# The router's bias as a one-row product, the two largest read in PSUM, and eps added by GpSimd

## What was changed

The bias is no longer added by VectorE: TensorE adds it with a second product into the same PSUM columns, a row of ones (1 x 128) times one row of the bias (1 x 8), and VectorE's max and max_index read PSUM. GpSimd adds eps to the variance, after it has negated the mean. Two memsets of one column (held) ahead of bn_stats and bn_aggr are left out. GpSimd sets the row of ones at the start. From step 20 on TensorE waits for max_index of the step before, where it waited for the bias addition. The other lines of the diff are counts of the start's semaphore, names and buffers.

```diff
                     s = (v0 - 5) % SLOTS
                     pool.wait_ge(mv2_ready, v - 4)
                     g.tensor_scalar(nmean2[s][:], mv2[s][:, 0:1], -1.0, 1.0, ALU.mult, ALU.mult).then_inc(nmean2_ready, 1)
+                    g.tensor_scalar(veps2[s][:], mv2[s][:, 1:2], EPS_IN, 1.0, ALU.add, ALU.mult).then_inc(veps2_ready, 1)
                     pool.wait_ge(veps2_ready, v - 4)
                     g.tensor_tensor(rstd2[s][:], veps2[s][:], half[:, 0:1], ALU.pow).then_inc(nmean2_ready, 1)
                     pool.wait_ge(nmean2_ready, 2 * v - 8)
...
             def largest_two(t):
-                dve.wait_ge(logits_ready, t + 1)
-                v_.max(top[:, t, :], logits[:, t, :]).then_inc(top_ready, 1)
+
+                v_.max(top[:, t, :], psV[:, 400:400 + EXPERTS]).then_inc(top_ready, 1)
                 dve.wait_ge(top_ready, t + 1)
-                v_.max_index(top_i[:, t, :], top[:, t, :], logits[:, t, :]).then_inc(top_i_ready, 1)
+                v_.max_index(top_i[:, t, :], top[:, t, :], psV[:, 400:400 + EXPERTS]).then_inc(top_i_ready, 1)
...
-                if runs(v0, 6, steady):
-                    if v0 == 6:
-                        dve.wait_ge(row_in, 16)
-                        dve.wait_ge(col_in, 16)
-                    t = bass.ds(v - 6, 1)
-                    v_.tensor_tensor(logits[:, t, :].rearrange("p a e -> p (a e)"), psV[:, 400:400 + EXPERTS],
-                                     r_b, ALU.add).then_inc(logits_ready, 1)
                 if runs(v0, 4, steady):
                     s4, t = (v0 - 4) % SLOTS, bass.ds(v - 4, 1)
 
                     dve.wait_ge(out_done, v - 3)
-                    v_.memset(held[:], 0.0)
                     v_.bn_stats(raw2[s4][:], x1[:, t, :].rearrange("p a d -> p (a d)")).then_inc(raw2_done, 1)
                     dve.wait_ge(raw2_done, v - 3)
-                    v_.memset(held[:], 0.0)
                     v_.bn_aggr(mv2[s4][:], raw2[s4][:]).then_inc(mv2_ready, 1)
-                    dve.wait_ge(mv2_ready, v - 3)
-                    v_.tensor_scalar(veps2[s4][:], mv2[s4][:, 1:2], EPS_IN, None, ALU.add).then_inc(veps2_ready, 1)
...
                     chunk_stats(v0 + 1)
                 if v == 6:
+                    dve.wait_ge(row_in, 16)
+                    dve.wait_ge(col_in, 16)
                     v_.tensor_copy(before16, col_sb[:, P + EXPERTS:2 * P + EXPERTS]).then_inc(consts_ready, 1)
...
                     if v0 == 6:
                         pe.wait_ge(col_in, 16)
+                        pe.wait_ge(row_in, 16)
                     pe.wait_ge(attT_sb, v - 3)
                     if v0 > 19:
-                        pe.wait_ge(logits_ready, v - 6)
+                        pe.wait_ge(top_i_ready, v - 6)
                         pe.wait_ge(placed_ready, BATCH_NO[v - 1] + 1)
-                    last = t_.matmul(psV[:, 400:400 + EXPERTS], cols_sb[s][:, 1, :], r_w, start=True, stop=True)
+                    t_.matmul(psV[:, 400:400 + EXPERTS], cols_sb[s][:, 1, :], r_w, start=True, stop=False)
+                    last = t_.matmul(psV[:, 400:400 + EXPERTS], one_row[:], r_b[0:1], start=False, stop=True)
                 if v0 >= 3:
                     last.then_inc(pv_ps, 1)
```

More of the change, by code:

```diff
@@ L108, in xattn_moe_kernel @@
         xrow = sb("xrow", [P, PAIRS, 2, ROW])
-        logits = sb("logits", [P, PAIRS, EXPERTS])
         top = sb("top", [P, PAIRS, 8])
@@ L152, in xattn_moe_kernel @@
         nmr2 = [sb(f"nmr2_{i}", [P, 1]) for i in range(SLOTS)]
-        held = sb("held", [P, 1])
+        one_row = sb("one_row", [1, P])
         raw2 = [sb(f"raw2_{i}", [P, 6]) for i in range(SLOTS)]
@@ L230, in xattn_moe_kernel @@
         x2_kept = sem("x2_kept")
-        logits_ready = sem("logits_ready")
         blank_ready = sem("blank_ready")
@@ L315, in _ @@
             g.memset(half[:], -0.5).then_inc(pool_const, 1)
+            g.memset(one_row[:], 1.0).then_inc(pool_const, 1)
             for i in range(SLOTS):
@@ L318, in _ @@
                 g.memset(nmax[i][:], 0.0).then_inc(pool_const, 1)
-            pool.wait_ge(pool_const, 1 + 2 * SLOTS)
+            pool.wait_ge(pool_const, 2 + 2 * SLOTS)
             for i in range(SLOTS):
                 g.memset(k_stack[i][96:P], 1.0).then_inc(pool_const, 1)
-            pool.wait_ge(pool_const, 1 + 3 * SLOTS)
+            pool.wait_ge(pool_const, 2 + 3 * SLOTS)
             for i in range(SLOTS):
@@ L325, in _ @@
                     g.memset(vbd[i][64 * b:64 * b + 64, b, :, 16:17], 1.0).then_inc(pool_const, 1)
-            pool.wait_ge(pool_const, 1 + 5 * SLOTS)
+            pool.wait_ge(pool_const, 2 + 5 * SLOTS)
             def rstd_of(c):
@@ L547, in step @@
                     choose(BATCH_NO[v], BATCHES[v])
-            dve.wait_ge(pool_const, 1 + 5 * SLOTS)
+            dve.wait_ge(pool_const, 2 + 5 * SLOTS)
             steps(dve, step)
@@ L558, in _ @@
             a.dma_start(bo_row[:], bo.to_broadcast([P, D])).then_inc(c_in, 16)
-            act.wait_ge(pool_const, 1)
+            act.wait_ge(pool_const, 2)
             a.activation(act_warm[:], half[:, 0:1], ACT.Exp)
@@ L562, in _ @@
             act.wait_ge(const_ready, 11)
-            act.wait_ge(pool_const, 1 + 5 * SLOTS)
+            act.wait_ge(pool_const, 2 + 5 * SLOTS)
             def stacks(v, v0):
```

## The program it belongs to

```python
x = x + cross_attention(layernorm(x, eps=1e-5), ctx)      # 2048 tokens x 128
h = layernorm(x, eps=1e-5)
logits = h @ router_w.T + router_b                        # 2048 x 8
topk_vals, topk_idx = top_k(logits, 2)
w = softmax(topk_vals)
y = sum over the two experts e of w * (gelu(h @ w1[e].T + b1[e]) @ w2[e].T + b2[e])
x = x + layernorm(y + h, eps=1e-12)
```

## The kernel as it stood

| | |
|---|---|
| median of 3 runs | 276.96 us |
| profiled execution, its own time | 276.28 us |
| its span in the profile | 274.5 us |
| TensorE busy | 204.1 us (74%) |
| VectorE (DVE) busy | 183.2 us (67%) |
| ScalarE (ACT) busy | 146.4 us (53%) |
| GpSimd (POOL) busy | 134.3 us (49%) |
| mean granted TensorE clock | 0.901 |
| chain that ended last, by engine | PE 40%, DVE 28%, ACT 10%, issue 8%, POOL 6%, DMA 5% |

### One profiled run, no edit

One profiled execution on the slowest core, in us unless ns is written; L12 is line 12 of the kernel. 1 busy time (PEld: TensorE's weight loads), 2 busy tenths in 40 slices (PEclk: granted clock), 3 DMA queues, 4 the chain that ended last, 5 costly groups with the idle time before them and its releaser, 6 DMA issues.

```text
span 274.5 us, 7153 instructions
## 1 busy us (share of the span) xinstructions
PE 204.1 (74%) x1937; PEld 166.4 (61%) x1953; DVE 183.2 (67%) x819; ACT 146.4 (53%) x433; POOL 134.3 (49%) x225
## 2 busy tenths in 40 slices
PE   6675999999988888987545489999999989990000
PEld 1454777777777777765432178878787878780000
DVE  3469788899999989987546755555555555530794
ACT  2262677888876676553322055555555556540671
POOL 7456625544477855574557204443535353442290
PEclk9686899999999999999955979999999999997555
DMA  5755965555122400010001121121211112202713
GB/s 144 213 207 205 381 249 202 204 203 204 48 69 69 126 22 20 22 40 19 22 20 52 37 50 58 50 71 54 61 59 58 58 58 57 59 31 79 256 38 115
DMA packets 21034, 27.36 MB, mean 100 GB/s; under 512 B 2848, under 2 KB 16416, under 8 KB 19984
## 3 DMA queue, kind: packets, MB, share of 16 engines
q1 hardware_dynamic: 18448, 22.23, 24.7%
q0 software_dynamic: 2272, 4.67, 5.1%
q10 hardware_dynamic: 288, 0.14, 0.3%
HBM read 12.40 MB, written 14.63 MB: 98 GB/s over the span
## 4 chain that ended last, share of the span: by engine, by line
PE 40%; DVE 28%; ACT 10%; issue 8%; POOL 6%; DMA 5%; SPq 1%; POOLq 0%; DVEq 0%; ACTq 0%
DVE qbd L498 6%; PE psT L1205 5%; PE psRk L1205 5%; PE psRq L1205 5%; PE psS L1192 3%; PE psV L739 3%; DVE kbd L504 3%; PE psS L1194 2%; PE psA L1179 2%; PE psS L1193 2%; DMA y_rows<-y,dst 2%; ACT q_stack L609 2%; DVE nmax L472 2%; POOL rstd L386 2%; ACT xrow L599 2%
## 5 line engine op out<-in xcount | busy, mean ns | idle before, releaser
L960 POOL DMA_INDIRECT y_rows<-y,dst x39 | 37.3, 958 | 59.6 <-DVE y L1061 58.0
L1148 ACT ACTIVATE h<-psS,b_now 128x128 f32<-128x128 f32 x104 | 29.7, 368 | 30.7 <-PE psS L1194 28.4
L739 PE MATMUL psV<-vbd,pT_all 128*128 128x136 f32 (+3 forms) x256 | 34.3, 278 | 4.6 <-DVE att L485 4.5
L372 POOL DMA_INDIRECT slot_rows<-xrow,pos x32 | 32.1, 1004 | 9.3 <-issue 9.3
L739 PEld LDWEIGHTS psV<-vbd,pT_all 128*128 128x128 f32 x256 | 31.5, 190 | 7.1 <-issue 4.7
L472 DVE TENSOR_REDUCE nmax<-psS 128x8 f16<-128x512 f32 x32 | 21.8, 681 | 7.0 <-PE psS L654 6.5
L498 DVE TENSOR_SCALAR qbd<-q_stack,cst 128x512 f16<-128x512 f16 x64 | 22.3, 410 | 2.9 <-ACT q_stack L609 2.6
L595 ACT ACTIVATE pT_all<-psT 128x1024 f32<-128x1024 f32 x16 | 16.4, 1023 | 14.7 <-PE psT L719 14.7
L384 POOL TENSOR_SCALAR nmean<-mv 128x1 f32<-128x1 f32 x16 | 3.1, 196 | 39.6 <-DVE mv L533 39.6
L1192 PE MATMUL psS<-xg_hi,w_hi 128*128 128x128 f16 x104 | 21.5, 230 | 0.2
L1194 PE MATMUL psS<-xg_hi,w_lo 128*128 128x128 f16 x104 | 21.3, 227 | 0.0
(11 more groups left out here) (173 smaller groups left out, 606.8 us busy)
## 6 DMA issues: line engine op xcount, KB each, us to landing
slot_rows<-blank SPq DMA_DIRECT2D x8, 1032.0 KB, 5.1
w_raw<-w_ffn SPq DMA_DIRECT2D x16, 256.0 KB, 2.9
xg_row<-slot_rows SPq DMA_DIRECT2D x39, 64.5 KB, 1.8
w_raw<-y_rows SPq DMA_DIRECT2D x4, 512.0 KB, 5.7
x_sb<-x_rows SPq DMA_DIRECT2D x4, 256.0 KB, 3.4
ctx<-ctxT SPq DMA_DIRECT2D x16, 64.0 KB, 2.0
row_sb<-rows SPq DMA_DIRECT2D x1, 827.5 KB, 5.4
out<-x SPq DMA_DIRECT2D x3, 256.0 KB, 2.3
```

What stands on the lines that cost most here:

```text
L372: g.indirect_dma_start(slot_rows, bass.IndirectOffsetOnAxis(pos[:, t, i:i + 1], 0), xrow[:, t, i, :], None).then_inc(rows_out, 16)
L739: last = t_.matmul(psV[:, P + 34 * hp:P + 34 * upto].rearrange("p (h b c) -> p b h c", b=2, c=17), pT[s3][:, hp // 2, P * (hp % 2):P * (hp ...
L960: g.indirect_dma_start(y_rows, bass.IndirectOffsetOnAxis(dst[u % GROUP][:], 0), y[u % 3][:], None).then_inc(y_out[u % 3], 16)
L1148: last = a.activation(h[r][:, P * c:P * c + P], psH[r][:, P * c:P * c + P], ACT.Gelu, bias=b1_now[r][:, c:c + 1])
```

## Measured

Change in run time: +1.9%.

The kernel after takes 282.0 us (median of 4 runs, 281.66 to 282.24), where the kernel before took 276.92 us beside it (275.84 to 277.18): 1.019 times as long, interval 1.016 to 1.022. The profiled execution took 281.66 us, its span is 279.6 us; before it was 276.28 us and 274.5 us.

A forecast was written before the change was run, and what follows sets the result against it. The prediction took a once-per-step circle of waits through VectorE, GpSimd and ScalarE to bound much of the attention loop, VectorE and TensorE the rest. Sum: 276.96 + 2.3 + 0.26 - 0.5 = 279.0 us, range 277.0 to 280.6.

The forecast's parts named there:

- the pace-setting circle: Attention loop, 39 to 64 and 80 to 115 us: waits circle VectorE, GpSimd, ScalarE once per step; eps joins GpSimd's part.
- VectorE gains nothing there from losing the bias addition: Same circle, x to mv: 0.52 us with or without the bias addition, so removing it gives nothing back.
- +0.26 us per pass: GpSimd between negated mean and power: eps costs 0.19 us plus 0.07 us of waiting by the power.
- 9 passes: Attention loop: the chain passes GpSimd's power in 9 steps, each paying 0.26 us for eps, 2.3 us together.
- I count these as even: At 66 us and from 116 us: VectorE sheds 0.1 to 0.2 us a step, TensorE's product adds about 0.15 us.
- 0.5 us for the memsets: VectorE in the circle: leaving out two memsets saves 0 to 0.06 us per pass, up to 0.5 us.
- 0.26 us for GpSimd's last pass before the closing scatters: End of the attention loop: eps delays GpSimd's last pass once more, adding 0.26 us.
- The rival that VectorE is the real limit: Attention loop: each of 16 steps gets 0.15 us shorter, giving 274.6 us; faster by over 0.5% got 0.12.

## Review

### Why the prediction was wrong

The forecast was 279.0 us with a range of 277.0 to 280.6, slower; the kernel took 282.0 us, 5.1 us more than before instead of 2.1. The side was right, and so was the mechanism of eps on the pace-setting circle; its price per step, the number of steps and the price of the one-row product were too small.

**The cause.** Two parts of the change slow the kernel, and both do it by lengthening a chain of short operations, not by filling an engine. With eps alone moved to GpSimd the kernel took 280.04 us (+3.1); with eps left on VectorE and all the rest of the change it took 279.68 us (+2.7); with the one-row product also left out, 276.38 us (-0.5). Put on top of the other part, each is worth 2.2 to 2.3 us: 282.0 against 279.78 us with the bias back on VectorE and no second product, and against 279.68 us with eps back. Reading PSUM and leaving out the two memsets are no part of it: the kernel that took 276.38 us does both. It adds no bias at all, and its last two steps are 0.2 us shorter than before the change, just what VectorE's bias addition took there.

**Right: eps on GpSimd lies on the pace-setting circle, and VectorE gains nothing there from losing the bias addition.** The circle runs once per step through VectorE's residual addition x and its mean and variance (mv), GpSimd's negated mean, power and their product, ScalarE's copies and VectorE again. The steps from 39 us on went from 6.72 to 7.09 us, and from x to mv the chain needs 0.51 us after the change and 0.52 us before.

**Wrong: "+0.26 us per pass", the price of eps on GpSimd in one step.** It measured 0.36 us. The forecast counted the operation (0.19 us) and the wait behind it (0.07), but not that GpSimd leaves a gap of 0.08 us between the negated mean and eps, though neither reads the other. Before the change the power had started right at the end of the mean, and I took that for GpSimd's pace between any two operations. The run with eps ahead of the mean shows that this gap-free start belongs to the power behind an operation it doesn't depend on: the step fell to 6.95 us and the kernel to 280.88 us. The Trainium skill (GPSIMD Engine Reference, Elementwise — side-by-side cycle accounting) tells of a dispatch cost for each GpSimd instruction. The trace agrees in kind: an operation on one column costs 0.19 us and a gap beside it.

**Wrong: "9 passes", the number of steps that pay for eps.** The chain of waits showed the circle in 9 steps and other work between 66 and 80 us. But before the change the step from 66.14 to 72.84 us took 6.70 us, against 6.71 us for the step ahead of it, which the chain put on the circle:

```profile
66.14 0.18 DVE L533 BATCH_NORM_AGGREGATE mv<-raw 128x2 f32<-128x6 f32 x1
72.84 0.18 DVE L533 BATCH_NORM_AGGREGATE mv<-raw 128x2 f32<-128x6 f32 x1
```

So two paths were tied there and the chain named one of them. All 11 steps between the first and the twelfth mv got longer, by 4.35 us together and 0.40 us each. By 9 x 0.26 the forecast had 2.3 us.

**Wrong: "I count these as even", for the closing steps (from the twelfth mv to the last max).** The forecast set VectorE's lost work (0.1 to 0.2 us a step) against about 0.15 us a step for the second product. The closing steps did come out near even (31.60 us before, 31.36 after), but by luck, from two terms that were both far larger. The one-row product makes the signal to VectorE 0.31 us later per step at full clock and 0.54 us later in each of the two last steps at half clock. With eps on VectorE it costs 1.99 us there in all (32.96 us with it, 30.97 without): 0.31 us in each of three steps, 1.05 us in the stretch with the two last ones, and nothing in the step between, where the granted clock fell at 141 us in the kernel with the product and at 139 us in the one without. With eps on GpSimd it costs 1.48 us (31.36 against 29.88). The forecast priced it by the queue time of the 128-row product ahead of it; what counts is how much later the last product of the group ends. The Trainium skill (TensorE: Matmul & The Clock Gate, LDWEIGHTS (loading the stationary operand)) says that a weight load is priced by its columns and not by its rows. The trace agrees: the load of 1 x 128 ones took 0.29 us for its two passes, that of 128 x 128 took 0.30 us.

**Missed: what gives it back.** With eps alone moved the closing steps got 2.17 us shorter (31.60 to 29.43). The steps that took 6.84, 6.83 and 6.42 us took 6.42, 6.35 and 5.91, the next one 4.53 instead of 5.43, and the rest 0.14 us more. Three things in the timelines make them shorter. The first is the slot that eps itself left on VectorE, 0.17 us a step with its gap. The second is a coincidence on VectorE. Before the change, the small addition "both" and GpSimd's x_res (the residual with a bias, 128x128) start within 0.01 us of each other in steps 16 and 17, as here:

```profile
130.52 0.46 POOL L352 TENSOR_TENSOR x_res<-x_sb,bvo 128x128 f32<-128x128 f32 x1
130.53 0.47 DVE L66 TENSOR_TENSOR both<-chosen 128x8 f16<-128x8 f32 x1
```

With the changed kernel GpSimd comes to x_res later, and they don't meet:

```profile
128.18 0.17 DVE L66 TENSOR_TENSOR both<-chosen 128x8 f16<-128x8 f32 x1
128.91 0.46 POOL L351 TENSOR_TENSOR x_res<-x_sb,bvo 128x128 f32<-128x128 f32 x1
```

The addition takes 0.17 us instead of 0.47, on the path that sets the step there. It meets x_res in all four kernels with eps on VectorE (0.46 to 0.47 us), and in none of the four with eps on GpSimd (0.17 to 0.20 us), which is what delays x_res. The Trainium skill (SBUF — State Buffer, Who interferes with whom) says that a VectorE instruction with two inputs in SBUF and a GpSimd instruction that reads SBUF hold a shared port by turns, the later one blocked until the earlier ends. The trace agrees: the addition ends at 131.00 us, x_res at 130.98; in step 15 the addition starts 0.11 us behind x_res, takes 0.37 us and again ends 0.02 us behind it (117.34 and 117.32). No run moved x_res by itself, so that the port is the cause is inferred from these times.

The third is TensorE's granted clock. It fell from 2.4 to 1.2 GHz at about 138 us in the kernel before, 144 us with eps alone moved and 146 us in the kernel after. Two rows of the kernel before and two of the kernel after (stretch, its length, busy us with instructions of PE, PEld, DVE, ACT and POOL, granted clock, DMA share, GB/s):

```profile
134.00:138.00 4.00, 1.95 (x12) 1.05 (x12) 2.94 (x20) 0.68 (x2) 1.10 (x4) 1.00 0.06 19
138.00:142.00 4.00, 1.86 (x8) 1.33 (x8) 1.42 (x13) 0.37 (x1) 2.47 (x4) 0.54 0.10 33
138.00:142.00 4.00, 2.35 (x15) 1.50 (x15) 2.61 (x16) 0.22 (x1) 1.49 (x5) 1.00 0.05 17
142.00:146.00 4.00, 1.46 (x10) 1.14 (x10) 1.72 (x12) 0.83 (x3) 2.68 (x5) 1.00 0.10 33
```

So in the fourth of the closing steps TensorE's small products and the copy between them took 2.14 us at the lower level before (138.31 to 140.45) and 1.43 us at the upper one with eps alone moved (142.09 to 143.52), 0.71 of the 0.90 us that this step lost. Two of the products of that step in the kernel before, and with eps alone moved:

```profile
138.31 0.43 PE psA L760
139.41 0.80 PE psV L770 x2
```

```profile
142.09 0.24 PE psA L759
142.89 0.49 PE psV L769 x2
```

In the kernel before TensorE was busy for 1.95 of the 4 us ahead of the fall (134 to 138), and in the kernel after for 2.88 us in the same stretch. One execution of each kernel was traced; whether the change or chance moved the fall is not shown.

**The small terms.** The forecast took off 0.5 us for the memsets. The two kernels with eps on GpSimd and the bias addition on VectorE took 280.04 us with them and 279.78 us without, with ranges that overlap, and 80.87 and 80.80 us in the 11 steps: nothing clear. It added 0.26 us for GpSimd's last pass before the closing scatters; with eps alone moved, the stretch from the last mv to the second last max grew by 0.14 us (3.32 to 3.46), because before the change that stretch had run through VectorE and not through GpSimd.

**The rival that VectorE is the real limit** (274.6 us) fell: VectorE lost 2.9 us of busy time and the kernel got 5.1 us slower.

**Open.** About 1 us of the 5.1 us of span lies outside the attention steps, 0.4 us ahead of the first mv and 0.5 us in the expert stage. The row of ones accounts for 0.14 us of GpSimd's start; in the run with eps alone moved, which has no row of ones, the first mv still came 0.9 us later than before. The rest may be a difference between executions; that was not tested. The same holds for the expert stage, from the first xg_hi on: it took 116.2 to 116.7 us in six of the eight traced kernels, and 117.8 and 118.8 us with eps ahead of the mean and with the product made twice.

### What to carry to other kernels

A chain of waits names one path. Where the steps it leaves out have the same length as those it shows, another circle is tied with it, and an operation on the shared stretch must be counted in every one of these steps. Price a small operation by start-to-start distances between operations of its own kind on that engine, gaps included, and a small product by how much later it makes the last product before the signal end. Work moved from a busy engine to an idle one saves nothing when the idle one stands in the middle of the circle.

### What the runs showed that was not expected

- GpSimd: two independent one-column operations (mean, eps) are 0.27 us apart from start to start, of which 0.08 us is a gap; the power behind one it doesn't depend on starts with no gap. Swapping two such operations was worth 0.14 us a step and 1.1 us in all.
- TensorE: a product of one row and 8 columns in f32 (0.38 us) is no cheaper than one of 128 rows (0.29 us). Behind it, it made the signal 0.31 us later at full clock and 0.54 us later at half clock.
- VectorE: an addition of 128x8 elements took 0.47 us when it met x_res on GpSimd and 0.17 us otherwise.
- TensorE's granted clock fell from 2.4 to 1.2 GHz at 138 us of the span before the change and at 144 us with eps alone moved; the products and the copy of one step took 2.14 us at the lower level and 1.43 us at the upper one.
